# Window attention on one core: later output projection, transposes and query last, fp32 query, two windows added on GpSimd

### What does this kernel compute?

```python
q = split(rmsnorm(x_tokens, gamma_q) @ Wq.T)
kn = rmsnorm(ctx, gamma_kv)
k = split(kn @ Wk.T)
v = split(kn @ Wv.T)
mask = (jnp.abs(ctx_pos - ctx_index_per_token[:, :, None]) <= 1)[:, None]
scores = jnp.einsum('bhqd,bhkd->bhqk', q, k) / math.sqrt(hd)
w = jnp.where(mask, jnp.square(jax.nn.relu(scores)), 0.0)
denom = jnp.maximum(w.sum(-1, keepdims=True), EPS_DEN)
out = jnp.einsum('bhqk,bhkd->bhqd', w / denom, v)
return x_tokens + out.transpose(0, 2, 1, 3).reshape(B, T, D) @ Wo.T
```

### Which lines change?

The query uses plain fp32 products on columns as loaded, with weights scaled once, so the high and low parts of the columns and of the query's weights go, and four pairs of columns are held in place of two. GpSimd adds window 1 of the weighted values to window 0, and TensorE transposes windows 0 and 2 alone. In the loop the output projection is of pair g - 3 and stands earlier, transposes and query stand last; ScalarE's and VectorE's lists are reordered, and the bank that relu and the sums use as scratch is kv_ps from pair 2 on.

```diff
+        xT_more = c_rows[:, :, :].rearrange("p u d -> p (u d)")[:, B * KC * ROWS:B * KC * ROWS + 4 * KC * P].rearrange(
+            "p (u s k t) -> p u s k t", u=2, s=2, k=KC)
+        pair_cols = (xT[:, 0], xT[:, 1], xT_more[:, 0], xT_more[:, 1])
+        wq_scaled = idx_bc[:, :].bitcast(F32).rearrange("p (k n) -> p k n", k=KC)
...
+        def scratch_bank(g):
+            return q_ps if g < 2 else kv_ps
...
+                        sp.wait_ge(q_done, g + 1)
+                        load_pair(g + 4)
...
-                def columns_low(g):
-                    pool.wait_ge(cols_high, g + 1)
-                    nc.gpsimd.tensor_tensor(xT_hl[:, g % 2, 1].rearrange("p s k t -> p (s k t)"),
-                                            xT[:, g % 2].rearrange("p s k t -> p (s k t)"),
-                                            xT_hl[:, g % 2, 0].rearrange("p s k t -> p (s k t)").bitcast(F32),
-                                            ALU.subtract).then_inc(cols_split, 1)
...
-                        w_sb[:, g % 2, :].unsqueeze(2).to_broadcast([P, 2 * WIN * H, HD]), ALU.mult).then_inc(pair_wv, 1)
+                        w_sb[:, g % 2, :].unsqueeze(2).to_broadcast([P, 2 * WIN * H, HD]),
+                        ALU.mult).then_inc(weighed, 1)
+
+                def add_windows(g):
+                    pool.wait_ge(weighed, g + 1)
+                    tiles = wv[:, g % 2, :].rearrange("p (s j d) -> p s j d", s=2, j=WIN)
+                    nc.gpsimd.tensor_tensor(tiles[:, :, 0, :], tiles[:, :, 0, :], tiles[:, :, 1, :],
+                                            ALU.add).then_inc(pair_wv, 1)
...
-                for g in range(NP):
-                    if g + 2 < NP:
-                        columns_low(g + 2)
+                for g in range(1, NP):
                     if g == NP - 1:
                         weigh_prior(0).then_inc(prior_wv, 1)
                         weigh_prior(1).then_inc(pair_wv, 1)
-                    elif g >= 1:
+                    else:
                         weigh(g - 1)
+                        add_windows(g - 1)
                     if g >= 3:
                         residual(g - 3)
...
-                def columns_high(g):
-                    act.wait_ge(xT_loaded[g % 2], 16 * (g // 2 + 1))
-                    if g >= 2:
-                        act.wait_ge(q_done, g - 1)
-                    nc.scalar.activation(xT_hl[:, g % 2, 0].rearrange("p s k t -> p (s k t)"),
-                                         xT[:, g % 2].rearrange("p s k t -> p (s k t)"), ACT.Copy).then_inc(cols_high, 1)
+                def scale_wq():
+                    act.wait_ge(wq_here, 16)
+                    act.wait_ge(gamma_here, 16)
+                    for k in range(KC):
+                        nc.scalar.activation(wq_scaled[:, k, :], wq_raw[:, k, :], ACT.Copy,
+                                             scale=gq_sb[:, k:k + 1]).then_inc(wq_ready, 1)
...
                 def rectify(g):
                     act.wait_ge(scored, g + 1)
-                    if g + 1 < NP:
+                    if g < 2:
                         act.wait_ge(pair_q, g + 2)
-                    nc.scalar.activation(rect_ps, score[:, g % 2, :], ACT.Relu).then_inc(rectified, 1)
+                    elif made_in(g) is not None:
+                        act.wait_ge(lo_ready, made_in(g) + 1)
+                    elif g % 2 == 1 and g // 2 + 1 < B:
+                        act.wait_ge(onehot_made, g // 2 + 2)
+                    nc.scalar.activation(rect_ps(g), score[:, g % 2, :], ACT.Relu).then_inc(rectified, 1)
                     act.wait_ge(rectified, g + 1)
                     if g >= 1:
                         act.wait_ge(pair_w, g)
-                    nc.scalar.activation(w_raw[:, :], rect_ps, ACT.Square).then_inc(squared, 1)
+                    nc.scalar.activation(w_raw[:, :], rect_ps(g), ACT.Square).then_inc(squared, 1)
...
-                    copy_out(g - 3)
-                    if g + 2 < NP:
-                        columns_high(g + 2)
                     values_copy(g, 0)
                     square_tokens(g, 0)
-                    attention_high(g - 2)
+                    copy_out(g - 3)
                     if g + 1 < NP:
                         values_copy(g, 1)
                     if g % 2 == 1 and g // 2 + 1 < B:
                         make_onehot(g // 2 + 1)
-                    if g % 2 == 0 and 2 <= g // 2 + 1 < B:
+                    if g % 2 == 0 and g // 2 + 1 < B:
                         spread_columns(g // 2 + 1)
-                    if g + 1 < NP:
-                        query_copy(g + 1)
-                    square_tokens(g, 1)
                     u = made_in(g)
                     if u is not None:
                         kv_high(u)
                         if u + 1 < B:
                             context_high(u + 1)
+                    attention_high(g - 2)
+                    square_tokens(g, 1)
                     rectify(g)
-                attention_high(NP - 2, kv_ps)
+                    if g + 1 < NP:
+                        query_copy(g + 1)
+                attention_high(NP - 2, q_ps)
...
                     product(g, 1)
-                    attention_low(g - 2)
                     reduce(g)
                     u = made_in(g)
                     if u is not None:
                         context_step(u)
+                    attention_low(g - 2)
...
+                    if b >= 2:
+                        pe.wait_ge(pair_w, 2 * b - 1)
                     bank = k_ps[:, 1, :] if b == 0 else kv_ps[:, :]
                     nc.tensor.matmul(bank, spread_st[:, b % 2, :], spread_mv[:, :], start=True, stop=True).then_inc(spread_done, 1)
 
-                def kv_project(u):
+                def kv_project(u, g):
+                    if g >= 3:
+                        pe.wait_ge(pair_w, g)
...
-                    pe.wait_ge(cols_split, g + 1)
+                    pe.wait_ge(cols_loaded[g % 4], 16 * (g // 4 + 1))
                     if g >= 1:
                         pe.wait_ge(pair_q, g)
-                    if g >= 2:
+                    if 2 <= g <= 3:
                         pe.wait_ge(pair_w, g - 1)
                     for s in range(2):
-                        last = project(q_ps[:, s * D:(s + 1) * D], xT_hl[:, g % 2, :, s], wq_hl)
+                        for k in range(KC):
+                            last = nc.tensor.matmul(q_ps[:, s * D:(s + 1) * D], pair_cols[g % 4][:, s, k, :],
+                                                    wq_scaled[:, k, :], start=(k == 0), stop=(k == KC - 1))
                     last.then_inc(q_done, 1)
...
+                def transpose_tile(to, slot, s, windows=range(WIN)):
                     at = s * WIN * D
                     for k in range(KC):
-                        for j in range(WIN):
+                        for j in windows:
...
-                        last = transpose_tile(a_ps[:, s * D:(s + 1) * D], g % 2, s)
+                        last = transpose_tile(a_ps[:, s * D:(s + 1) * D], g % 2, s, (0, 2))
...
+                query(2)
                 values(1, 0)
-                query(2)
-                values(1, 1)
 
                 pe.wait_ge(ident_ready, 1)
                 keys(2, 0)
-                kv_project(2)
+                kv_project(2, 2)
+                values(1, 1)
                 keys(2, 1)
                 values(2, 0)
                 transpose_sum(0)
                 values(2, 1)
                 query(3)
+
                 pe.wait_ge(wo_split, 1)
-                project_out(0)
-
                 for g in range(3, NP):
                     keys(g, 0)
                     values(g, 0)
-                    transpose_sum(g - 2)
+                    project_out(g - 3)
                     keys(g, 1)
                     values(g, 1)
                     if g % 2 == 1 and g // 2 + 1 < B:
                         spread(g // 2 + 1)
+                    u = made_in(g)
+                    if u is not None:
+                        kv_project(u, g)
+                    transpose_sum(g - 2)
                     if g + 1 < NP:
                         query(g + 1)
-                    u = made_in(g)
-                    if u is not None:
-                        kv_project(u)
-                    if g < NP - 1:
-                        project_out(g - 2)
-                pe.wait_ge(lo_ready, B)
-                pe.wait_ge(onehot_made, B)
-                keep_warm(5, kv_ps)
+                pe.wait_ge(pair_q, NP)
+                keep_warm(3, q_ps)
```

More of the change, by code:

```diff
@@ L199, in window_attention, with rect_ps, den_ps, inv_ps @@
         last_banks = (a_ps, v_ps[:, 0, :])
-        rect_ps = q_ps[:, 0:2 * WIN * H]
-        den_ps = q_ps[:, 128:128 + 2 * H].rearrange("p (t h) -> p t h", t=2)
-        inv_ps = q_ps[:, 192:192 + 2 * H].rearrange("p (t h) -> p t h", t=2)
+        def scratch_bank(g):
+            return q_ps if g < 2 else kv_ps
+        def rect_ps(g):
```

(65 more changed lines are left out.)

### What does the profiler show before the change?

How to read it: one execution, slowest core, us unless ns; L and a number is a source line. 1 busy time by engine, 2 the same in 40 slices (tenths; PEclk the granted TensorE clock), 3 DMA queues, 4 the chain that set the end, 5 groups by cost and what they waited for, 6 DMA issues and landing times.

```text
span 128.4 us, 2815 instructions
## 1 busy us (share of the span) xinstructions
PE 121.2 (94%) x926; PEld 114.8 (89%) x926; DVE 103.5 (81%) x192; ACT 97.8 (76%) x240; POOL 87.0 (68%) x62
## 2 busy tenths in 40 slices
PE   6999999799999999999999999999999999997970
PEld 6899889698997989998999899989999999995870
DVE  3793699958896896979797979796979797899660
ACT  4564898858997979988898889887988889682500
POOL 5005691836669494989598959895989894949800
PEclk9999999769999999999999999999999999999997
DMA  3895324860963588745883488448782102020233
GB/s 87 238 351 164 89 82 115 227 234 1 299 163 115 128 235 291 180 151 149 255 209 130 129 260 210 141 111 272 201 318 93 78 4 82 5 82 0 82 147 116
DMA packets 11237, 19.98 MB, mean 156 GB/s; under 512 B 1728, under 2 KB 3008, under 8 KB 11216
## 3 DMA queue, kind: packets, MB, share of 16 engines
q1 hardware_dynamic: 10896, 19.31, 49.6%
q10 hardware_dynamic: 320, 0.43, 1.0%
HBM read 10.03 MB, written 4.19 MB: 111 GB/s over the span
## 4 chain that ended last, share of the span: by engine, by line
PE 85%; DVE 6%; ACT 3%; issue 2%; POOL 0%; DVEq 0%; ACTq 0%; POOLq 0%
PE q_ps L1341 18%; PE o_ps L1341 16%; PE a_ps L1418 13%; PE v_ps L1391 9%; PE k_ps L1391 8%; PE kv_ps L1341 8%; PE v_ps L1330 4%; PE a_ps L1358 2%; ACT v_sb L695 1%; PE k_ps L1418 1%; PE v_ps L1358 1%; PE kv_ps L1370 1%; DVE table L980 1%; PE o_ps L1358 1%; PE kv_ps L1358 1%
## 5 line engine op out<-in xcount | busy, mean ns | idle before, releaser
L509 POOL TENSOR_TENSOR wv<-v_sb,w_sb 128x1536 f32<-128x1536 f32 x14 | 39.5, 2824 | 2.5 <-DVE w_sb L1031 1.8
L499 POOL TENSOR_TENSOR xT_hl<-xT,xT_hl 128x512 fp32r<-128x512 f32 x16 | 20.8, 1300 | 28.7 <-ACT xT_hl L664 28.7
L1041 DVE TENSOR_TENSOR prod<-k_ps,q_sb 128x768 f32<-128x768 f32 x32 | 30.6, 955 | 7.5 <-PE k_ps L1391 6.8
L1341 PE MATMUL q_ps<-wq_hl,xT_hl 128*128 128x256 f32 x192 | 27.2, 292 | 0.0
L1341 PEld LDWEIGHTS q_ps<-wq_hl,xT_hl 128*128 128x128 f32 x192 | 25.6, 197 | 0.7 <-issue 0.2
L695 ACT ACTIVATE v_sb<-v_ps 128x768 f32<-128x768 f32 x31 | 25.3, 815 | 1.2 <-PE v_ps L1391 1.0
L1049 DVE TENSOR_REDUCE score<-prod 128x96 f32<-128x1536 f32 x15 | 26.1, 1743 | 0.0
L1341 PE MATMUL o_ps<-wo_hl,aT_hl 128*128 128x256 f32 x180 | 24.3, 283 | 0.0
L1341 PEld LDWEIGHTS o_ps<-wo_hl,aT_hl 128*128 128x128 f32 x180 | 22.9, 188 | 0.7
L1418 PE MATMUL a_ps<-ident,wv 128*128 128x128 f32 x168 | 20.6, 272 | 0.0
L1418 PEld LDWEIGHTS a_ps<-ident,wv 128*128 128x128 f32 x168 | 18.7, 140 | 0.0
(11 more groups left out here) (123 smaller groups left out, 155.6 us busy)
## 6 DMA issues: line engine op xcount, KB each, us to landing
xT<-x_cols SPq DMA_DIRECT2D x16, 256.0 KB, 3.1
x_sb<-x_rows SPq DMA_DIRECT2D x8, 512.0 KB, 4.5
out<-x_sb SPq DMA_DIRECT2D x15, 256.0 KB, 2.9
table<-kv_hi SPq DMA_DIRECT2D x21, 128.0 KB, 2.7
table<-kv_lo SPq DMA_DIRECT2D x21, 128.0 KB, 2.4
cT<-ctx_cols SPq DMA_DIRECT2D x1, 396.0 KB, 7.7
o_sb<-wkv ACTq DMA_DIRECT2D x1, 256.0 KB, 3.1
o_sb<-wkv SPq DMA_DIRECT2D x1, 256.0 KB, 3.9
```

The costliest lines, as they stand in the source:

```text
L499: nc.gpsimd.tensor_tensor(xT_hl[:, g % 2, 1].rearrange("p s k t -> p (s k t)"), xT[:, g % 2].rearrange("p s k t -> p (s k t)"), xT_hl[:, g ...
L509: nc.gpsimd.tensor_tensor(wv[:, g % 2, :].rearrange("p (a d) -> p a d", d=HD), v_sb[:, g % 2, :].rearrange("p (a d) -> p a d", d=HD), w_sb ...
L1041: nc.vector.tensor_tensor(prod[:, s, :].rearrange("p (j d) -> p j d", j=WIN), k_win[:, 0:WIN * D].rearrange("p (j d) -> p j d", j=WIN), q_ ...
L1341: last = nc.tensor.matmul(to, columns[:, x, k, :], weights_hl[:, y, k, :], start=(n == 0 and k == 0), stop=(n == len(PARTS) - 1 and k == K ...
```

### What were the times without the change?

| what | value |
|---|---|
| time, median of 3 (lowest to highest) | 130.09 us (128.28 to 130.35) |
| profiled execution: its own time | 130.23 us |
| profiled execution: span | 128.4 us |
| mean granted TensorE clock | 0.98 |
| PE busy | 121.2 us, 94% |
| DVE busy | 103.5 us, 81% |
| ACT busy | 97.8 us, 76% |
| POOL busy | 87.0 us, 68% |
| chain that ended last | PE 85%, DVE 6%, ACT 3%, issue 2% |

### What was expected?

TensorE was taken to bound the steady loop at 6.5 us per pair. A gain of 1.8 us over the pairs, 2.3 us in all with the start, gave 127.8 us, range 124.0 to 131.8.

### Faster or slower?

Change in run time: +1.6%.

The changed kernel takes 131.41 us (median of 10 runs, 130.39 to 132.69); the kernel before took 129.97 us (10 runs, 128.15 to 130.35). Runs of one kernel lie up to 2.3 us apart, so the ratios are of undisturbed runs alone: 1.0163, 95% interval 1.0102 to 1.0224. It is slower by 1.6%. The profiled execution took 132.44 us, with a span of 130.3 us.

What follows compares the result with a forecast made beforehand.

Steps and rivals of the forecast that it cites:

- the sum: Whole kernel: 1.8 us less over the pairs, 2.3 us less in all with the start, tail's chain kept.
- TensorE sets the pace, what shortens its stream counts: Steady loop: TensorE busy for all 13.00 of 13 us, so shortening its stream helps unless another loop grows past it.
- Transposes: TensorE, each pair: eight transposes in place of twelve, 0.10 us each, so 0.41 us less.
- Query: TensorE, each pair: four plain fp32 products replace twelve split ones, 1.71 us against 1.49, so 0.22 us more.
- The new loops: Steady loop: two new chains of waits, 5.9 and 6.9 us, mean 6.4, leaving 0.1 to 0.15 us gain per pair.
- the second one: Every second pair: context's projection waits for the weights, then transposes, query, copy and product follow; 6.9 us.
- The start: Start of the kernel: splits of the first columns and of the query's weights go, some 0.5 us less.
- The tail keeps its chain: End of the kernel: the tail after the last gather keeps its chain, with no change in time counted.
- The way to the other side: Steady loop: longer hand-overs make each pair about 6.9 us, TensorE idles, 133.5 us; slower by over 2% had 0.20.

### Why was the prediction wrong?

The main cause: in the stretch where the pipeline fills, one small VectorE instruction, the split of the third context into high and low part (context 2, 128x132, 0.28 us when alone), overlaps GpSimd's first weighing of values and does not end before it. The change moved it ahead of a reduce, where it took 2.71 us, and it also brought TensorE sooner to the projection that needs it (11.73 in place of 14.06 us after its first keys' product, some 1.5 us of which is a dip of the clock in that profile); TensorE idled 1.28 us for it and 0.82 us for the products behind it. With the split alone moved to a place before the weighing it took 0.28 us, both waits were gone (0.55 us for a copy of values on ScalarE came in their place), the stretch from pair 1 to pair 4 fell from 20.31 to 18.78 us, and the ratio to the kernel before fell from 1.0163 (1.0102 to 1.0224) to 1.0070 (1.0028 to 1.0111), about 1.2 us of the 2.1 us lost. With GpSimd made to wait and the order kept, the split took 0.28 us as well. With the split put back behind the reduce, where it had stood, it took 0.89 us but ended 0.15 us after the weighing again, and the time did not fall (ratio 1.0222). So it is the overlap that costs, and not the one place. How the loss is shared between VectorE's new list and TensorE's is open: the kernel before with only the split moved had a ratio of 1.0167 (1.0077 to 1.0258), and no run has TensorE's new list alone. The Trainium skill, SBUF — State Buffer, section Who interferes with whom, has this rule: a VectorE instruction with two inputs in SBUF contends with a GpSimd instruction that reads SBUF, and the one that issues later blocks fully until the other ends. By that rule the trace agrees: the split reads cT and cT_hl, both in SBUF, and ends 0.15 us after the weighing, while the products and reduces beside other weighings, with at most one SBUF input, keep their 0.95 and 1.75 us.

The step that failed: the sum had terms for the steady loop and the start, took the tail as unchanged, and had none for the fill, where the change reorders three engines' lists. By stretch, in the profiles, from the first keys' product on:

| stretch | in the sum | measured |
|---|---|---|
| start, to pair 1 | 0.5 us less | 0.18 us more |
| fill, pair 1 to pair 4 | no term | 0.80 us more (estimate without the dip of the clock in the profile before: 1.9 to 2.3) |
| loop, to pair 15 | 1.8 us less, over all pairs | 0.68 us less |
| end | unchanged | 0.80 us more |

Point by point:

- "TensorE sets the pace, what shortens its stream counts": right for the loop, but the sum read the loop alone. The range (124.0 to 131.8 us) just holds the time; the side is wrong, 1.6% slower in place of 1.8% faster. The missing term of the fill is the largest part of that, if the dip of the clock is taken out of the profile before; the loop's gain was 1.1 us too large, and the start and the end were 0.7 and 0.8 us off.
- Transposes, 0.41 us less per pair: measured 0.36 us from start to start, and 0.44 us with the shorter wait of the group behind them.
- Query, 0.22 us more: measured 1.54 us to the next start, and 0.19 us more in the keys' group behind it (0.54 in place of 0.35); 1.73 us in place of about 1.47, so 0.26 us more. The estimate from the fp32 warm-up products (1.71 us) was good.
- The new loops, with a mean of 6.4 us per pair: measured 6.96 and 5.92 us, 6.44 us on the mean, where 6.9 and 5.9 had been said. But the pairs of before took 6.49 us, so that 0.045 us per pair was left, not 0.10 to 0.15. Over the eleven pairs from pair 4 to pair 15 it made 0.68 us. The loop that holds is the second one (weights, spread or projection, transposes, query, copy, product), in both kinds of pairs: with the query's copy put ahead of relu the pairs in the middle took the same 12.88 us for two.
- The start, 0.5 us less: nothing of it is seen. TensorE was not waiting for the column splits there: from the six small products of the first contexts' scales to the first keys' product it took 2.97 us before (11.19 to 14.16 us), and the same 2.97 us in the changed order with the split put back (11.25 to 14.22 us), where these products ran at the same pace. In the traces the stretch from the first keys' product to the second keys of pair 1 grew from 8.66 to 8.84 us, with the longer query in it.
- "The tail keeps its chain": from the first keys of pair 15 to the end it grew from 16.64 to 17.44 us. The last query's copy now waits behind the relu of the pair before it, so the first product of pair 15 starts 1.36 us after its keys' product in place of 0.61. With the copy put ahead of relu 0.39 us came back. The output product that moved into the last pair (1.53 us of TensorE's stream) may be the rest; no run has that alone.
- The way to the other side that the prediction named, loops at 6.9 us in each pair and 133.5 us, did not happen.

Together, in the two profiles, this makes 1.10 us more from the first keys on; the time says 2.1 us. Much of the difference is likely the dip of the clock in the profiled execution of before: its granted clock was 0.50 from 24.40 to 27.50 us, after TensorE had idled 0.77 us, which cost it 1.1 to 1.5 us by my estimate (a query there took 2.56 us in place of 1.44); without it the profiles would show 2.2 to 2.6 us. Executions of this kernel with a higher granted clock are indeed shorter: of 23 of them, the eleven with a mean granted clock of 0.992 or more took 128.19 to 128.80 us, and the ten with 0.980 or less, as in the profiled one, 129.87 to 130.74 us. That the lower clock comes from the same dip in all of the ten is not shown. How the 0.7% that is left once the split stands before the weighing is shared out stays open. Candidates that the traces show are the end (17.72 against 16.64 us) and the idle time of TensorE in pair 3 (0.51, 0.20 and 0.91 us, none before), of which the last is the wait for the one-hot matrix that the query used to cover. With the split there and also the query's copy ahead of relu the ratio is 1.0031 (0.9988 to 1.0074): the two repairs bring the changed kernel back to the one before, not ahead of it.

### What carries over to other kernels?

When a change reorders the hand-written fill of a pipeline, cost the fill by its own rows: here the gain per round was 0.045 us, and one instruction of 0.28 us in the wrong place cost about 1.2 us, more than the 0.68 us that all eleven rounds of the loop gave. For each VectorE instruction with both inputs in SBUF, look at what GpSimd is doing at its new place; compare its duration with the same line's median, since a blocked instruction shows as busy, not as idle (2.71 us against 0.28 us here). Ask when it will end, too, and not only where it stands: behind the reduce it was blocked for 0.6 us only and ended just as late. And before counting a saving on the engine that is busy all the time, compute the round that the new waits close, and compare it with the old round, not with the saved work.

### What did the runs show of the hardware?

- The blocked VectorE instruction is booked as busy: 2.71 us in three kernels, 0.90 and 0.89 us where it met the last part of the weighing, 0.28 us alone. Each ends 0.15 us after the GpSimd instruction. So does the split of context 1 in the kernel before, which took 0.59 us beside a cast on GpSimd, and 0.30 us in the changed kernel, where GpSimd stood idle.
- An fp32 product of 256 columns shows as two records and took 0.39 to 0.43 us; twelve fp32r products of the same width, three for each fp32 one, took 1.44 to 1.49 us and four fp32 ones 1.54 to 1.73 us. So here one full fp32 product costs about what three fp32r products cost or a little more (0.39 to 0.43 against 0.36 to 0.37 us), and no splits on other engines.
- In the kernel before, the granted clock stood at 0.50 from 24.40 to 27.50 us, after TensorE had idled 0.77 us; in the same kernel with the split moved it did so a little later, after 0.78 us of idle time. The query in that stretch took 2.56 and 2.46 us in place of 1.44. In the changed kernel 1.28 us of idle time in the fill were followed by no such fall.
- At the start TensorE's products of 256 columns started 0.21 us apart, later 0.12 us, with the granted clock of the profile at 1.00 in most of them all the while; the switch came between about 5 and 12 us. Between two kernels that both began their table products at 7.54 us this moved the first keys by 1.97 us (12.99 and 14.96 us), about as much as the whole effect that was looked for.
